# One core, attention and MoE in one kernel: the order in which VectorE empties the projection bank, and the MoE routing one step earlier

### What is the reference?

```python
# x: (4, 1024, 128); two layers of pre-norm attention + MLP, then a MoE layer
for i in range(2):
    xl = _ln(x, ln1_g[i], ln1_b[i])
    q, k, v = (xl @ w + b for w, b in ((wq, bq), (wk, bk), (wv, bv)))     # 2 heads of 64
    q, k = rotary(q) / 8, rotary(k)
    probs = softmax(einsum('bqhd,bkhd->bhqk', q, k))
    x = x + einsum('bhqk,bkhd->bqhd', probs, v).reshape(b, s, h) @ wo
    hid = _ln(x, ln2_g[i], ln2_b[i]) @ w1 + b1                            # 512 wide
    x = x + (hid * sigmoid(1.702 * hid)) @ w2
x = layernorm(x_in + x)
scores = sigmoid(x @ gate_w.T)                                            # 16 experts, the best 4 of scores + gate_b
comb = 2.5 * chosen scores / their sum                                    # 0 for the others
y = sum_e comb[:, e] * ((silu(x @ w1_e.T) * (x @ w3_e.T)) @ w2_e.T) + shared expert
x = layernorm(x + y)
```

### What does the change do?

In the attention steps VectorE's copies out of the q, k, v bank move to the front of each step. In odd steps the copy of the transposed probabilities comes next, then the activations. In the MoE tiles the gate product of the next tile goes from step 3 to step 2 and its routing from steps 3 to 7 to steps 2 to 6 (the first tile keeps its places). The last tile's result goes through the bank one step later, and its normalisation as well.

```diff
--- before.py
+++ after.py
@@ -423,7 +423,6 @@
                         pe.wait_ge(moe_loaded, 16 * 7)
                     pe.wait_ge(m_read, 3 * g + 1)
                     pe.wait_ge(xlo_done, g + 1)
-                    after(pe, f_read, g - 1)
                     for t in range(HT):
                         last = nc.tensor.matmul(mbank[:, t * EXPERTS:(t + 1) * EXPERTS], xtt[par][:, t * P:(t + 1) * P], gwt[:],
                                                 start=True, stop=True)
@@ -432,6 +431,7 @@
                         pe.wait_ge(cat_zeroed, 1)
                     pe.wait_ge(cat_done, g + 1)
                     pe.wait_ge(m_read, 3 * g + 2)
+                    after(pe, f_read, g - 1)
                     for t in range(HT):
                         last = nc.tensor.transpose(mbank[:, t * P:(t + 1) * P], cat[:, t, :].bitcast(F32), ident[:])
                 last.then_inc(m_filled, 1)
@@ -517,8 +517,7 @@
 
                 pe.wait_ge(yt_done, g + 1)
                 if g + 2 < MTILES:
-                    pe.wait_ge(m_read, 3 * (g + 2) + 1)
-                    pe.wait_ge(xlo_done, g + 3)
+                    pe.wait_ge(m_read, 3 * (g + 2) + 2)
                 else:
                     pe.wait_ge(m_read, 3 * MTILES)
                 for t in range(HT):
@@ -534,12 +533,12 @@
                         gate_up(g, par, p + 1)
                     elif has_next:
                         gate_up(g + 1, 1 - par, 0)
-                    if has_prev and p == 2:
-                        finish(g - 1)
                     if has_next and p == (1 if has_prev else 2):
                         prepare(g + 1, 1 - par, 0)
-                    if has_next and p == 3:
+                    if has_next and p == (2 if has_prev else 3):
                         prepare(g + 1, 1 - par, 1)
+                    if has_prev and p == 3:
+                        finish(g - 1)
                     if STAGES * g + p in TAIL_AT:
                         stage_c(BLOCKS - 1, *C_ORDER[TAIL_AT[STAGES * g + p]][:3])
                     if STAGES * g + p >= 2:
@@ -744,15 +743,15 @@
                         copy_attention(BLOCKS - 1, TILES - 1)
                     if g > 0 or p > 0:
                         hx_high(STAGES * g + p - 1)
-                    prepared = (1 if g > 0 else 2, 3, 8)
+                    prepared = (1, 2, 8) if g > 0 else (2, 3, 8)
                     if g + 1 < MTILES and p in prepared:
                         prepare(g + 1, 1 - par, prepared.index(p))
                     if p == 1 and g > 0:
                         sum_out(g - 1)
                     if g + 2 < MTILES and p in (4, 5):
                         norm3(g + 2, range(2 * (p - 4), 2 * (p - 4) + 2))
-                    if g > 0 and p in (6, 7):
-                        norm4(g - 1, range(2 * (p - 6), 2 * (p - 6) + 2))
+                    if g > 0 and p in (7, 8):
+                        norm4(g - 1, range(2 * (p - 7), 2 * (p - 7) + 2))
                     if STAGES * g + p in TAIL_AT:
                         mlp_item(BLOCKS - 1, *C_ORDER[TAIL_AT[STAGES * g + p]][:3])
             hx_high(STAGES * MTILES - 1)
@@ -1017,11 +1016,11 @@
                      11: [("route", k) for k in range(1, 5)], 12: [("route", k) for k in range(5, 9)],
                      13: [("end", k) for k in range(4)]}
             AHEAD = {8: (1, 0), 9: (1, 1), 10: (1, 2), 14: (2, 0), 15: (2, 1)}
-            NEXT = {1: [("low", 0)], 3: [("route", 1), ("route", 2)], 4: [("route", 3), ("route", 4)],
-                    5: [("route", 5), ("route", 6)], 6: [("route", 7), ("route", 8), ("end", 0), ("end", 1)],
-                    7: [("end", 2), ("end", 3)]}
-            FIRST_NEXT = {2: NEXT[1], **{p: NEXT[p] for p in range(3, 8)}}
-            LAST = {2: [0], 3: [1], 4: [2]}
+            ROUTING = [[("route", 1), ("route", 2)], [("route", 3), ("route", 4)], [("route", 5), ("route", 6)],
+                       [("route", 7), ("route", 8), ("end", 0), ("end", 1)], [("end", 2), ("end", 3)]]
+            NEXT = {1: [("low", 0)], **{2 + i: what for i, what in enumerate(ROUTING)}}
+            FIRST_NEXT = {2: [("low", 0)], **{3 + i: what for i, what in enumerate(ROUTING)}}
+            LAST = {3: [0], 4: [1], 5: [2]}
 
             def tail(e):
 
@@ -1080,6 +1079,10 @@
 
                 if u == 0 and has_late:
                     gelu(n - 2, 1, CHUNKS - 1)
+                if has_a and u in (10, 12):
+                    qk_out(n + 1, u - A_QKV - 1)
+                if has_a and u == 14:
+                    v_out(n + 1, 1 - par, 1)
                 if has_c:
                     if u == 2:
                         stats2(n - 1, 0)
@@ -1092,10 +1095,6 @@
                         split_xl2(n - 1, u // 12)
                     if u == 10:
                         gelu(n - 1, 0, 3)
-                if has_a and u in (10, 12):
-                    qk_out(n + 1, u - A_QKV - 1)
-                if has_a and u == 14:
-                    v_out(n + 1, 1 - par, 1)
                 for i in range(2):
                     if u + 2 < UNITS:
                         maxes(n, u + 2 + i)
@@ -1133,6 +1132,13 @@
 
                 if u == 1 and has_late:
                     mlp_out(n - 2, 1)
+                if has_a and u in (9, 11):
+                    qk_out(n + 1, u - A_QKV - 1)
+                if has_a and u == 13:
+                    v_out(n + 1, 1 - par, 0)
+                if has_c and u == 11:
+                    mlp_out(n - 1, 0)
+                copy_probs(n, u // 2)
                 if has_a and u == 5:
                     xnorm1(n + 1, 0)
                 if has_c:
@@ -1140,16 +1146,8 @@
                         gelu(n - 1, 0, 0)
                     if u == 9:
                         gelu(n - 1, 0, 2)
-                    if u == 11:
-                        mlp_out(n - 1, 0)
                     if u in (13, 15):
                         gelu(n - 1, 1, u - 13)
-                if has_a and u in (9, 11):
-                    qk_out(n + 1, u - A_QKV - 1)
-                if has_a and u == 13:
-                    v_out(n + 1, 1 - par, 0)
-                copy_probs(n, u // 2)
-                if has_c:
                     if u in (1, 3):
                         attention_out(n - 1, 1 - par, u // 2)
                     if u == 7:
@@ -1300,7 +1298,7 @@
                 for p in range(STAGES):
                     if p == 1 and g + 2 < MTILES:
                         rstd3(g + 2)
-                    if g > 0 and p == 4:
+                    if g > 0 and p == 5:
                         rstd4(g - 1)
                     if g == 0 and p in (2, 7):
                         rstd2(BLOCKS - 1, p // 7)
```

### What does the profiler show before the change?

One profiled execution on the slowest core, in us unless ns is written; L12 is line 12 of the kernel. 1 busy time (PEld: TensorE's weight loads), 2 busy tenths in 40 slices (PEclk: granted clock), 3 DMA queues, 4 the chain that ended last, 5 costly groups with the idle time before them and its releaser, 6 DMA issues. The chain is left out here.

```text
span 861.1 us, 15807 instructions
## 1 busy us (share of the span) xinstructions
PE 751.0 (87%) x5992; PEld 594.2 (69%) x5992; DVE 579.5 (67%) x1379; ACT 515.2 (60%) x974; POOL 163.0 (19%) x208
## 2 busy tenths in 40 slices
PE   5799898988898998889888888988898799999996
PEld 3567667766675786677667767867676687787774
DVE  5566765675586557656756856577679478777675
ACT  2666576566647655755666575547736366666553
POOL 1000100110011001001100100011234255565554
PEclk9999999999999999999999999999999899999998
DMA  6000000000000000000000000200000000000000
GB/s 248 1 2 1 2 1 2 1 2 1 13 2 1 2 1 5 1 1 26 1 2 1 1 2 1 75 13 13 13 2 1 1 25 26 19 7 13 14 13 24
DMA packets 5546, 12.44 MB, mean 14 GB/s; under 512 B 992, under 2 KB 1632, under 8 KB 5344
## 3 DMA queue, kind: packets, MB, share of 16 engines
q1 hardware_dynamic: 5472, 11.44, 3.8%
HBM read 9.34 MB, written 2.10 MB: 13 GB/s over the span
## 5 line engine op out<-in xcount | busy, mean ns | idle before, releaser
L579 ACT ACTIVATE prob<-sc,nmax 128x1024 f32<-128x1024 f32 x128 | 143.4, 1120 | 112.6 <-DVE nmax L774 106.6
L774 DVE TENSOR_REDUCE nmax<-sc 128x1 f32<-128x1024 f32 x128 | 150.3, 1216 | 54.2 <-PE sc L318 54.1
L1244 POOL TENSOR_SCALAR ve<-mv 128x4 f32<-128x4 f32 x32 | 7.3, 228 | 536.0 <-DVE mv L784 379.6
L318 PE MATMUL sc<-qst 64*128 64x512 f32 x768 | 107.9, 413 | 0.8 <-DVE qst L806 0.6
L332 PE MATMUL ob<-ident,prob 128*128 128x128 f32 x512 | 80.4, 280 | 18.7 <-DVE pt L768 11.6
L332 PE MATMUL tb<-ident,prob 128*128 128x128 f32 x512 | 80.9, 281 | 16.4 <-ACT att L585 10.5
L875 DVE SCALAR_TENSOR_TENSOR act<-th,hb 128x512 f32<-128x512 f32 x64 | 44.4, 694 | 65.8 <-ACT hb L623 65.7
L318 PEld LDWEIGHTS sc<-qst 64*128 64x128 f32 x768 | 68.5, 187 | 23.6 <-issue 9.6
L332 PEld LDWEIGHTS ob<-ident,prob 128*128 128x128 f32 x512 | 59.7, 142 | 32.4 <-DVE pt L768 13.9
L571 ACT COPY pt<-tb 128x512 f32<-128x512 f32 x96 | 56.7, 590 | 41.2 <-PE tb L332 41.2
L332 PEld LDWEIGHTS tb<-ident,prob 128*128 128x128 f32 x512 | 59.6, 143 | 31.3 <-ACT att L585 14.6
(11 more groups left out here) (155 smaller groups left out, 1376.1 us busy)
## 6 DMA issues: line engine op xcount, KB each, us to landing
xn<-x_in SPq DMA_DIRECT2D x8, 256.0 KB, 2.8
out<-pt SPq DMA_DIRECT2D x8, 256.0 KB, 2.0
x<-x_in SPq DMA_DIRECT2D x3, 512.0 KB, 9.2
cw<-c_w SPq DMA_DIRECT2D x2, 515.0 KB, 6.7
tab<-tables SPq DMA_DIRECT2D x1, 1024.0 KB, 7.6
tab<-moe_w SPq DMA_DIRECT2D x2, 512.0 KB, 4.2
aw<-a_w SPq DMA_DIRECT2D x2, 258.0 KB, 4.1
x<-x_in SPq DMA_DIRECT2D x2, 256.0 KB, 2.9
```

Of the source, the lines that this page charges most:

```text
L318: last = nc.tensor.matmul(sc[h][:, kh * HALF:(kh + 1) * HALF], qst[par][0][rows, ql, t * P:(t + 1) * P], qst[par][1][rows, kl, kh * HALF:( ...
L579: nc.scalar.activation(prob[h][:], sc[h][:], ACT.Exp, bias=nmax[:, u % 4:u % 4 + 1], accum_out=rowsum[:, par, u:u + 1]).then_inc(exp_done, 1)
L774: nc.vector.tensor_reduce(nmax[:, u % 4:u % 4 + 1], sc[h][:], AX.X, ALU.max, negate=True).then_inc(max_done, 1)
```

### What were the times without the change?

| what | value |
|---|---|
| median of 3 runs | 869.5 us (862.93 to 871.76) |
| the profiled execution | 863.19 us, its span 861.1 us |
| TensorE matmul busy | 751.0 us (87%) |
| VectorE busy | 579.5 us (67%) |
| ScalarE busy | 515.2 us (60%) |
| GpSimd busy | 163.0 us (19%) |

### Did it help?

The edit saved 6.5% of the run time.

The changed kernel takes 812.92 us (810.82 to 813.78, 4 runs), the kernel before 870.63 us (862.93 to 872.49): a ratio of 0.9349, 95% interval 0.9289 to 0.9410. The change is worth 57.7 us; 17 were forecast.

What follows compares the result with a forecast made beforehand. TensorE was taken to bound both halves, so only its waits could come back: 15 us for the bank plus 4 for MoE, less 2 for collisions, 17 us, so 869.5 - 17 = 852.5. Predicted 853 us, range 843 to 863.

Steps and rivals of the forecast that it cites:

- 2 for collisions: Whole kernel: 2 us taken off the 19 us sum for new collisions, leaving 17 us.
- the term for the bank: Attention steps: 60% of TensorE's 25.6 us of waits for the q, k, v copies, some 15 us, is regained.
- TensorE is the bound, and the bank is where it waits: Both halves: TensorE busy 751.0 of 861.1 us; attention waits 14.6 us for q and k copies, 11.0 for v.
- the discount: Attention: the part of the 25.6 us beyond the regained 60% turns into waits for hb, att and the maxes.
- the step for which the forecast worked out an example: Attention step with VectorE idle 1.99 us for hb: TensorE would wait about 0.5 us for hb instead of 1.87.
- The strongest way to lose: Attention: late activations cost about 1.5 us twice per iteration, 18 us; norm4 collisions add 3: 873 us; slower by over 1%, 0.05.
- Routing a step earlier removes the wait for cat: MoE tiles: routing one step (about 2.5 us) earlier removes TensorE's 7.1 us wait for cat; 4 us taken.
- the allowance for ScalarE's normalisation in step 8: MoE: ScalarE's norm4 in step 8 gives back some of the 7.1 us cat wait; 4 us taken.

### Why was the prediction wrong?

The main cause of the 57.7 us is the place of VectorE's copies out of the q, k, v bank. Moved alone to the front of the steps, they brought the kernel from 868.4 to 830.3 us, 38.1 us. The copy of the transposes ahead of LayerNorm and activations adds about 10 us on top (830.3 to 820.2), and the MoE order 7.3 us (820.2 to 812.9). That is 55.5 us; the other 2.2 are the difference between two measurements of the kernel before (870.6 and 868.4). The forecast was 17 us: 15 for the bank, 4 for MoE, less 2 for collisions. The mechanism was right, and the term for the bank was sized at less than half.

**TensorE is the bound, and the bank is where it waits: right, but not the whole.** TensorE's matmuls were busy 87% of the span and waited 26.1 us for the bank; after the change they wait 1.6 us. They also waited 11.6 us for VectorE's copy of the transposes, which the forecast did not look at. The mechanism was the stated one: VectorE runs its instructions in order, and the copy of a full bank stood behind an activation that waited for ScalarE. The Trainium skill (Perfetto Trace Analysis, Tensor Engine Instruction (MATMUL, LD_WEIGHTS)) says that VectorE's execution queue is strictly first in, first out; the trace agrees, the copy starting 0.61 us after the activation in front of it began, with the bank full for 2.6 us (its fill ended at 354.37 us, the copy began at 357.01).

**Sixty per cent of the waits for the bank come back (15 of 25.6 us), the rest turns into waits for hb, for att and for the maxes: wrong, and the largest miss.** The run with the bank's copies alone moved measured 38.1 us, and its waits for the bank fell from 26.1 to 1.6 us. Nothing turned into other waits of TensorE: for hb (ScalarE's copy of an MLP product) and att (its copy of the attention values) it waited 24.2 us before, 19.5 us with the bank's copies alone moved and 23.6 us after the full change. ScalarE waited longer for the maxes (VectorE's row maxima of the scores), 119.0 us instead of 106.6, but TensorE's wait for ScalarE's exponentials stayed at 2.7 us. The likely reason, read from the order of the instructions and not isolated, is that ScalarE's part (tanh, hb, exponential) hung on TensorE's next products: when TensorE stopped waiting, ScalarE's results came earlier too.

So the discount had no ground: it named waits that could follow, but none of them had a time in the trace that stood just behind the bank's wait. In the step for which the forecast worked out an example, it was near: about 0.5 us of waiting for hb instead of 1.87 us for the bank. There the changed kernel's weight load waited 0.45 us for hb, the interval between two exponentials of ScalarE got 1.07 us shorter and the next one 1.33.

The gain even exceeds the recorded waits. Leaving out the iterations with a fall of the clock, the intervals between exponentials that end in steps 9, 10, 12 and 14 got shorter by 1.07, 1.33, 1.03 and 1.62 us, 5.0 us per iteration, where the waits for the bank were some 4.35 us (26.1 over six). The rest is not idle time. In one iteration without a fall of the clock, 77.58 us before and 71.25 us after, TensorE's idle time fell by 5.2 us, as much as its waits for the bank and for the transposes' copy (5.0 us), and its busy time fell by 1.1 us with the same 642 matmuls. Part of that may be the start behind a wait, which the profile counts as busy: four transposes took 0.66 us behind a wait and 0.60 without one.

**The strongest way to lose, activations that come late for ScalarE's double buffer and for the w2 product: did not happen.** In step 9 the activation began 0.2 us after the end of hb instead of at once. TensorE's wait of the w2 product for the activations went only from 3.0 to 4.0 us. And VectorE, which now has other work before them, sat idle for hb 31.4 us instead of 65.7.

**The copy of the transposes: left out of the sum.** The copy of the transposed probabilities out of their bank was named in the forecast only as what the activation moves behind. But the same move put it ahead of the LayerNorm of step 5, whose four instructions take 1.1 us, while TensorE waits up to 1.6 us for just that copy. In the kernel before it is TensorE's second longest wait, 11.6 us. It fell to 4.5 us; with the LayerNorm put ahead of the copy again the kernel took 820.9 us, 8 us more: 1.0 us in each of the seven iterations that have this LayerNorm, and 0.5 us more in two of them, where the clock fell. This move is worth something only together with the other one: alone it left the kernel at 870.1 us (ratio 1.0032, 0.9999 to 1.0066). It shortens step 6 by 1.0 us and pushes the bank's copies back, which lengthens step 11 by 0.9 and step 9 by 0.2 us; TensorE's waits for the bank grew from 26.1 to 37.1 us.

**Routing a step earlier removes the wait for cat, the routing coefficients: right, its size too small.** Forecast were 4 us. With the MoE part put back alone the kernel took 820.2 us, 7.3 more than the changed kernel, and the MoE part 235.5 us instead of 227.7: the whole recorded wait of 7.1 us returned with it. The step that was taken as 2.5 us is about 2.8 us in the trace (25 us for a tile of nine), which changes nothing here; the allowance for ScalarE's normalisation in step 8 was not needed, and neither were the 2 us for collisions.

**What the clock did: not in the forecast.** In the attention part of before the granted clock fell five times to half, each time for about 3.4 us and after a stall of 1.6 to 1.8 us: for instance step 14 of one iteration, seen in three windows.

```profile
220.00:223.00 3.00, 0.93 (x6) 0.63 (x6) 2.14 (x4) 2.99 (x8) 0.00 (x0) 1.00 0.00 0
223.00:227.00 4.00, 4.00 (x19) 3.50 (x18) 1.62 (x3) 0.42 (x1) 0.00 (x0) 0.57 0.19 44
227.00:228.00 1.00, 1.00 (x10) 0.80 (x10) 0.00 (x0) 0.99 (x3) 0.00 (x0) 1.00 0.29 105
```

TensorE worked 0.93 of 3 us, waiting 1.84 us of them for the copy of v; then the granted clock was 0.5 from 223.3 to 226.7 us, 1.2 GHz instead of 2.4 (0.57 is the mean of the window). Step 14 took 8.2 us with such a fall and 6.65 us without, so one costs 1.6 us; three of the six iterations had one there, and one had one in step 6, at 0.5 us. The fifth lay in the last iteration. After the change the six iterations had none, with the wait for v down to 0.2 us, and the last one had one as before. The Trainium skill (TensorE: Matmul & The Clock Gate, What's actually happening) says that the clock is gated by how busy TensorE has lately been; the trace agrees, since the falls of these iterations lie behind stalls of 1.6 to 1.8 us. Their absence is 5.3 us (3 x 1.6 + 0.5) of the 44.3 that attention lost in the profiled executions. It isn't the main cause: with the bank's copies alone moved the profile had six falls in attention, four of them around step 6, and was still 32.7 us shorter.

The clock also accounts, as far as the runs show, for the difference between profile and median: the profiled executions differ by 49.5 us, the medians by 57.7. The runs of before spread from 862.9 to 873.5 us, those of after only over 3 us. Of the twenty runs of the kernel before that stood beside the experiments, the nine up to 866.4 us had a mean granted clock of 0.976 to 0.982, and the nine from 868.8 us on 0.972 to 0.974; the profiled one had 0.982. One fall of 3.4 us to half lowers the mean of such a run by 0.002, so the longer runs have, by estimate, four or five falls more than the profiled one, which at 1.6 us each is 6 to 8 us. So by estimate 5 us of the gain in the profiles, and some 10 to 13 us of that in the medians, are falls of the clock that the changed kernel does not have. In which steps the falls of the longer runs lie stays open, as none of them was traced.

### What carries over to other kernels?

When an in-order engine empties a single-buffered bank that the bounding engine must fill next, put that copy first in its step and the work that waits for a third engine last; six moved copies in each iteration brought 38 us of 868 here. As a first guess, take the recorded waits of the bounding engine as the gain at full size, as they came back here, unless a named instruction, with a time from the trace, waits just behind them, and read every wait of its list against the diff: a move often shortens a second one. Test two reorderings together as well as apart, since the copy of the transposes brought nothing alone and 10 us with the other.

### What did the hardware show?

Behind a stall of 1.8 us, in a TensorE stream that is otherwise nearly full, the granted clock was half for about 3.4 us, but not each time: the same stall in step 14 was followed by a fall in three of six iterations. So a stall of 1.8 us cost either 1.8 or, with the 1.6 us of the fall, 3.4 us. And falls move. With the bank's waits gone they appeared behind the stall of 1.6 us for the transposes' copy, where step 6 then took 7.88 instead of 7.39 us. With only the copy of the transposes moved ahead, TensorE stalled 2.04 us for the q and k copies in step 10 of each of the six iterations, and the clock fell behind three of them (8.1 to 8.2 us for the step instead of 6.58).
